# Writing the loop over three Fourier layers out as straight code

**Profile.** How to read it: one execution, slowest core, us unless ns; L and a number is a source line. 1 busy time by engine, 2 the same in 40 slices (tenths; PEclk the granted TensorE clock), 3 DMA queues, 4 the chain that set the end, 5 groups by cost and what they waited for, 6 DMA issues and landing times. The chain is left out here.

```text
span 4605.7 us, 101008 instructions
## 1 busy us (share of the span) xinstructions
PE 3890.6 (84%) x39477; PEld 2992.3 (65%) x39477; DVE 2226.8 (48%) x4633; ACT 2019.6 (44%) x3050; POOL 659.7 (14%) x444
## 2 busy tenths in 40 slices
PE   0099999998999999989999999899999995686168
PEld 0078888843888888348888872588888625562046
DVE  6544444532454455225445451344544504968756
ACT  1144454466444444654544447454454472221012
POOL 0001221220022122100212230011221300001020
PEclk9999999999999999999999999999999997588579
DMA  8511211110021020102112001020210001000000
GB/s 200 185 27 63 73 34 64 43 56 4 22 84 64 24 82 22 57 2 74 33 64 83 24 22 57 22 65 22 84 64 22 22 3 32 1 1 0 0 1 10
DMA packets 168531, 208.43 MB, mean 45 GB/s; under 512 B 156387, under 2 KB 158664, under 8 KB 159859
## 3 DMA queue, kind: packets, MB, share of 16 engines
q1 hardware_dynamic: 166370, 178.13, 13.5%
q10 hardware_dynamic: 1680, 23.60, 2.1%
HBM read 142.57 MB, written 59.12 MB: 44 GB/s over the span
## 5 line engine op out<-in xcount | busy, mean ns | idle before, releaser
L821 ACT ACTIVATE h<-tp,gb 128x512 f32<-128x512 f32 x640 | 551.3, 867 | 345.2 <-PE tp L493 339.7
L845 POOL TENSOR_TENSOR rstd<-var,mhalf 128x16 f32<-128x16 f32 x192 | 558.7, 2910 | 42.9 <-POOL var L842 42.9
L485 PEld LDWEIGHTS main<-convw,h 128*128 128x128 f32 x3072 | 380.9, 197 | 149.4 <-issue 149.4
L784 DVE TENSOR_REDUCE ssum<-sq 128x16 f32<-128x512 f32 x512 | 345.7, 682 | 273.2 <-ACT sq L809 270.3
L842 POOL TENSOR_TENSOR var<-ssum,eps 128x16 f32<-128x16 f32 x192 | 41.6, 217 | 3018.7 <-DVE ssum L784 3018.7
L534 PE MATMUL main<-fwd_w,pix 128*128 128x96 f32 x4096 | 464.8, 276 | 7.0 <-ACT pix L626 7.0
L534 PEld LDWEIGHTS main<-fwd_w,pix 128*128 128x128 f32 x4096 | 459.8, 192 | 10.2 <-DVE pix L626 8.6
L493 PE MATMUL tp<-ident,xn 128*128 128x128 f32 x2560 | 405.9, 282 | 51.8 <-DVE xn L775 21.5
L485 PE MATMUL main<-convw,h 128*128 (+1 forms) x3072 | 428.6, 288 | 0.0
L452 PE MATMUL aux<-inv_r,yd 96*48 96x64 f32 x8192 | 419.9, 256 | 5.2 <-DVE zq L626 2.3
L452 PEld LDWEIGHTS aux<-inv_r,yd 96*48 96x48 f32 x8192 | 388.8, 185 | 43.3 <-issue 34.7
(11 more groups left out here) (264 smaller groups left out, 5989.4 us busy)
## 6 DMA issues: line engine op xcount, KB each, us to landing
mixw<-mix_scratch SPq DMA_DIRECT2D x15, 4608.0 KB, 15.0
y_scratch<-t_w SPq DMA_DIRECT2D x256, 144.0 KB
yd<-y_scratch SPq DMA_DIRECT2D x32, 1152.0 KB, 7.1
mix_scratch<-mixw SPq DMA_DIRECT2D x64, 288.0 KB, 4.7
mixw<-mix_scratch ACTq DMA_DIRECT2D x1, 4608.0 KB, 13.5
h<-in_L_tok_w1r ACTq DMA_DIRECT2D x6, 576.0 KB, 10.1
h<-in_L_tok_w1i ACTq DMA_DIRECT2D x6, 576.0 KB, 10.2
h<-in_L_tok_w2r ACTq DMA_DIRECT2D x6, 576.0 KB, 18.7
```

Of the source, the lines that this page charges most:

```text
L485: mm = pe.matmul(bank[:, 128 * i:128 * i + 128], h[:, (u * S + 4 * c + i) * 128:(u * S + 4 * c + i) * 128 + 128], convw[:, layer, :] if l ...
L784: dve.tensor_reduce(ssum[:, c % 4, :], sq[:, c % 2, :].rearrange("p (n c) -> p n c", c=CH), AX.X, ALU.add).then_inc(red_done, 1)
L821: act.activation(out, in_, fn, bias=gb[:, 1, stage:stage + 1] if l is None else gb[:, 1, bass.ds(stage, 1)], scale=gb[:, 0, stage:stage + ...
L845: pool.tensor_tensor(rstd[:, c % 4, :], var[:, c % 4, :], mhalf[:, :], ALU.pow).then_inc(rstd_done, 2)
```

**Starting point.**

- median of 3 runs: 4603.88 us (4601.17 to 4608.25)
- profiled execution, its own time: 4607.51 us
- its span: 4605.7 us
- mean granted clock of TensorE: 0.942
- instructions: 101008
- PE, PEld, DVE, ACT, POOL busy: 84%, 65%, 48%, 44%, 14%

**Task.**

```python
h = layer_norm(x @ fc0_w + fc0_b, ln0_g, ln0_b)            # 3 -> 32 channels
for i in range(LAYERS):                                     # LAYERS = 4
    x1 = spectral_conv(h, w1, w2)                           # 2-D FFT, 12x12 (twice) low modes mixed, inverse
    x2 = jnp.einsum('bchw,oc->bohw', h, conv_w[i]) + conv_b[i]
    h = layer_norm(x1 + x2, ln_g[i], ln_b[i])               # over channels
    if i < LAYERS - 1:
        h = gelu(h)
h = gelu(h @ fc1_w + fc1_b); h = gelu(h @ fc2_w + fc2_b); h = h @ fc3_w + fc3_b
```

**Modification.** The inner `Fori` over the three layers becomes a Python loop, on PE, DVE, ACT and POOL by the shared `program`, and on SP. The engines' streams then hold the body of `layer` three times in a row inside the loop over the groups, which stays a `Fori`; l is a plain number in all of it.

```diff
@@ -906,7 +906,7 @@
         def program(eng, embed, layer, last, mlp):
             with eng.Fori(0, GROUPS) as g:
                 embed(g)
-                with eng.Fori(0, LAYERS - 1) as l:
+                for l in range(LAYERS - 1):
                     layer(g, l)
                 last(g)
                 mlp(g)
@@ -994,7 +994,7 @@
                 def layers(g):
                     for u in range(UNITS):
                         sp_spectrum(sp, g, 0, u, None)
-                    with sp.Fori(0, LAYERS - 1) as l:
+                    for l in range(LAYERS - 1):
                         for u in range(UNITS):
                             if u == 0:
                                 sp.wait_ge(main_full, base_of(g, 1, 0, l)[0] + NCH // 2)
```

**After the run.** The edit saved 1.0% of the run time.

Timed side by side, the changed kernel takes 4556.08 us in the median of 4 runs (4554.38 to 4559.28), the kernel before 4602.52 (4600.42 to 4608.25): a ratio of 0.9898, 95% interval 0.9881 to 0.9915. Forecast were 4557 us, in 4543 to 4579. The profiled execution of the changed kernel took 4554.57 us, its span is 4552.8.

A forecast was written before the change was run, and what follows sets the result against it. PE, busy 84% of the span, was taken as the bound. Jumps 39.3, loads 6.2 + 1.5 and operands 0 made 47.0 us off the profiled 4607.51: 4560.5, so a median of 4557, range 4543 to 4579 us.

The forecast's parts named there:

- The jumps: Inner layer loop: PE's eight taken branches cost 39.3 us, 4.9 each, as idle time and low clock; all of it goes.
- What is late next: At a layer's start: ACT's last PSUM copy and DVE's negated copy come next, but nothing takes the place of the gap.
- The loads: ACT's table loads in the layers: 20 of 24 go, 6.2 us in layers 2 and 3 plus 1.5 in layer 1.
- the split in halves: Layer 1, one of two table loads gone: half of the pair's 0.77 us, 4 x 0.39 = 1.5 us.
- the 497 to 501 that were given as a sign: Pass of the three layers: 497 to 501 us would show that the jumps' cost had gone.
- Static operands: L485, L571 and L821 lose their register addresses: taken as 0, bounds 0 and 2 us of gain.
- The sum: Whole kernel: 39.3 + 6.2 + 1.5 = 47.0 us off the profiled 4607.51, so 4560.5, median 4557.
- the 6 that were allowed: Outside the passes: a change of more than 6 us would mean the effect is not confined to the loop.
- the 5 us of luck: Whole kernel: unchanged code varies between passes, so about 5 us may come out either way; widens both range ends.
- A: Before L482: the gap is PE's wait for ACT's copies and stays, only the loads go, 4596 us; chance 0.06.
- B: Straight code: instruction-fetch stalls come back at other places; 4580 us if half the gain is lost; chance 0.07.
- C: DVE's waits: one more register operation each, 3.0 us a unit, 4629 us if all on the path; chance 0.03.

The follow-up runs named there:

- experiment 1: Against the kernel before, only PE's three layers written out; DVE, ACT, POOL and SP keep the loop: 4570.73 us, ratio 0.9917.
- (5): The changed kernel, but on PE alone each layer copy stands in a hardware loop of one turn: 4551.56 us, ratio to before 0.9886.
- (2): Against the kernel before, only ACT's three layers written out; PE and the others keep the loop: 4600.24 us, ratio 0.9985.
- (4): Against the changed kernel, layer 1 written out but layers 2 and 3 in a hardware loop on every engine: 4567.18 us, ratio to before 0.9913.
- (3): The changed kernel, but on all engines each layer copy stands in a hardware loop of one turn: 4557.91 us, ratio to before 0.9891.
- (7): Against the kernel before, PE and ACT written out; DVE, POOL and SP still loop over the layers: 4561.09 us, ratio 0.9904.
- (6): The changed kernel, but on ACT alone each layer copy stands in a hardware loop of one turn: 4560.61 us, ratio to before 0.9908.
- kernel 8: The changed kernel with the loop over the four groups written out too, no hardware loop left, all counts constants: 4529.17 us, ratio to before 0.9835.

**Why the prediction was right, step by step.**

**The jumps.** Forecast 39.3 us for eight, all of it PE's; measured 39.9 with PE alone straight (experiment 1), 1.9 of them the operands (5), and the gap stays when PE keeps the loop (2), halves in number with one jump (4) and goes with loops whose branch falls through (3). The method held: a unit of the same trace without the delay is the price of the delay. Its two parts, 3.75 us idle and 1.5 us of half clock, were in the trace.

**What is late next.** "Nothing takes the place of the gap" was right for experiment 1. But the prediction looked at the loops of ACT, SP and POOL and not at DVE's, which so stood at nothing without a reason, and it took the record of a branch, ACT's 40 to 54 ns, for its price, where DVE's next instruction comes some 3 us behind its branch (last section). With the loads gone too, the loops of DVE, POOL and SP cost 1.1 us a pass (7), 4.5 in all, and by the trace it is DVE that is late. As they were written out as well, this came out as a gain that was not forecast.

**The loads, and the loops of the other engines.** These are the terms that were mis-sized. Forecast were 7.7 us for the loads (0.77 for each pair, half of it in layer 1) and nothing for the loops of DVE, POOL and SP. From 499.78 us in experiment 1 to 496.17 it is 3.6 a pass, 14.4 in all. ACT's part, with DVE, POOL and SP in the loop, is 499.78 to 497.28 (7), 10.0 in all; the loops of the others, which the loads had hidden, are the last 4.5. Two things were wrong with the loads. I took unit 1 as unit 0 without loads, 82.94, but without them unit 0 takes 82.85 us in layer 2 and 82.49 in layer 3 of the changed kernel, against 83.69 in experiment 1. And the split in halves was wrong: the load before the first square costs 1.1 us, the gelu's nothing (6), and in layer 1 it is the first that goes. The compiler placed the loads as forecast, 2 in a group instead of 7. Both terms were too small, so a pass is 496.2 us, under the 497 to 501 that were given as a sign.

**Static operands.** Forecast 0, with bounds of 0 and 2 us; 0.5 a pass on PE (5), 1.9 in all, at the upper bound.

**The sum.** Forecast 47.0 us off the profiled 4607.51. The passes fell by 54.4, the time outside them rose by 1.4 (from 2566.7 to 2568.1 us, inside the 6 that were allowed), and the profiled execution fell by 52.9. The medians differ by 46.4, for the profiled execution of before was 5.0 above its median here and that of the changed kernel 1.5 below. The forecast median, 4557 against 4556.08, is closer than its steps deserve: 7 us too little in the passes met 8 us the other way (1.4 outside them, 6.5 between profiled executions and medians), and that is luck. The range did not need it: without the 5 us of luck on either side it is 4548 to 4574 and holds the result. (Its low end, with 7.7 more for the loads and 5 us of luck, adds up to 4544, not 4543.) The time outside the passes changes by itself. Windows of `last` (from the first matmul behind the layers to the first of the dense layers), first and third group of the kernel before:

```profile
889.77:984.34 94.57, 84.87 (x706) 62.87 (x706) 59.77 (x159) 43.87 (x69) 37.32 (x24) 0.98 0.14 31
2672.45:2772.36 99.91, 89.58 (x704) 67.17 (x705) 59.78 (x159) 44.14 (x69) 37.32 (x24) 0.92 0.14 29
```

The same code, 5.3 us apart, at 0.98 and 0.92 of the clock. In this stage PE has idle time between its matmuls and the clock falls at some of it, not the same in each group. What sets which is open; no run here is made for it.

**The rivals.** A fell by experiments 1 and 2. B (stalls at other places in straight code) fell: no first matmul has idle time, PE has no idle time marked "issue" inside the four passes, and they repeat to 0.05 us. The queue of instruction fetches (q8, 339 packets in the earlier trace rows) has fewer now, not more: 327 in the changed kernel and whenever PE is straight (1, 7) or its branch falls through (3, 5), 339 with the jumps of PE kept (2), 334 with half of them (4). So each jump of PE costs about 1.5 fetches of 16 KB beside the time. C (more register work for each wait) fell: L781, DVE's waits in the main part, has 284 register operations against 272 in the earlier trace rows, not one more for each wait. It was right only in that such work seems to have a price, which kernel 8 takes away.

**What to carry to other kernels.**

A hardware loop on the busiest engine can cost, at each taken branch, a stall and the low clock behind it; a unit of the same trace that begins without a jump gives the price at once. Where a compiler places table loads, look at what is known at each loop's head: writing out only the first turn can remove loads from all of them (28 to 8 in kernel 4). And an idle gap of some microseconds on TensorE is to be counted with the slower matmuls behind it: they added 3.4 us to the gap of 6.1 us at a group's head.

**What was not expected of the hardware.**

The taken branch costs PE 3.3 to 4.1 us whether the loop's body is one layer or a whole group (experiment 4 with 3.72 us idle; L907 after with 3476 ns in the median; over all traces its record is 3.31 to 4.07 us in 50 cases), and 67 to 99 ns where it falls through.

On the other engines the record of the branch does not hold its price. On ACT it is 40 to 54 ns, taken or not the earlier trace rows, on DVE 43 to 74. What a taken branch costs there is the time until the next instruction of the same queue. The view of L909 before, at the first jump (count, ns, start), then that of L912 in kernel 4:

```profile
L909 ACTq COMPARE_BRANCH  x1: 54/54/54, 546.9 to 546.9; - x1
L909 ACTq FUSED_REGOPS  x1: 106/106/106, 547.1 to 547.1; - x1
...
L909 DVEq COMPARE_BRANCH  x1: 74/74/74, 547.3 to 547.3; - x1
...
L909 DVEq FUSED_REGOPS  x1: 154/154/154, 550.5 to 550.5; - x1
```

```profile
L912 ACTq COMPARE_BRANCH  x1: 54/54/54, 712.6 to 712.6; - x1
...
L912 ACTq FUSED_REGOPS  x1: 128/128/128, 715.8 to 715.8; - x1
```

On DVE the next instruction comes some 3 us behind a taken branch, as on PE. On ACT it comes after 0.2 us in the kernel before and after some 3 us in kernel 4, though the body is one layer of about 300 instructions in both, and after some 2.4 us at the jump of the loop over the groups. So the price is neither the engine's alone nor the body's alone. What sets it is open. In kernel 4 ACT's stall is hidden, since PE too starts only at 716.15 us.
